# Sharing out the normalisation at the end of a graph-attention kernel

**Trace summary.** One profiled execution on the slowest core, in us unless ns is written; L12 is line 12 of the kernel. 1 busy time (PEld: TensorE's weight loads), 2 busy tenths in 40 slices (PEclk: granted clock), 3 DMA queues, 4 the chain that ended last, 5 costly groups with the idle time before them and its releaser, 6 DMA issues.

```text
span 711.0 us, 13034 instructions
## 1 busy us (share of the span) xinstructions
PE 555.3 (78%) x2823; PEld 400.6 (56%) x2823; DVE 513.2 (72%) x1450; ACT 351.5 (49%) x1177; POOL 413.2 (58%) x464
## 2 busy tenths in 40 slices
PE   9999999993387686867887677777878797887570
PEld 6988999991254454545555454454555455554340
DVE  7956231112479878888899878887878888888985
ACT  5544445544035454544645536454555536645532
POOL 0000100004777777777777777777777777777892
PEclk9999999996569999999999999999999889999885
DMA  7078969965757675766666766666766777674013
GB/s 240 1 297 320 317 244 328 361 245 142 190 142 193 186 195 158 188 190 195 184 165 196 192 190 177 171 192 185 198 172 174 191 191 187 174 190 117 24 58 124
DMA packets 76211, 134.84 MB, mean 190 GB/s; under 512 B 43736, under 2 KB 50941, under 8 KB 72962
## 3 DMA queue, kind: packets, MB, share of 16 engines
q1 hardware_dynamic: 55764, 76.68, 33.4%
q0 software_dynamic: 19120, 55.38, 30.1%
q10 hardware_dynamic: 1248, 1.93, 0.8%
HBM read 100.84 MB, written 33.11 MB: 188 GB/s over the span
## 4 chain that ended last, share of the span: by engine, by line
PE 28%; POOL 25%; issue 23%; DVE 10%; DMA 9%; ACT 2%; DVEq 1%; POOLq 1%; ACTq 0%; SPq 0%
POOL G L552 25%; PE psH L618 15%; DMA G<-table,idx 6%; PE psH L776 6%; PE psE L618 4%; DVE M L1353 3%; DMA xf<-in_xT 2%; POOLq L548 1%; DVE accW L1372 1%; DVE ohT L1270 1%; DVE st L1397 1%; PE psH L640 1%; PE psE L738 1%; PE psX L728 1%; DVE msd L1280 1%
## 5 line engine op out<-in xcount | busy, mean ns | idle before, releaser
L552 POOL DMA_INDIRECT G<-table,idx x391 | 374.5, 958 | 203.1 <-issue 110.4
L776 PE MATMUL psH<-M,onehot 128*128 128x264 f32 x880 | 256.4, 421 | 70.2 <-DVE M L1353 68.1
L776 PEld LDWEIGHTS psH<-M,onehot 128*128 128x128 f32 x880 | 165.6, 203 | 121.0 <-issue 52.4
L894 ACT ACTIVATE apart<-iota_f,negslot 128x128 f32<-128x128 f32 x440 | 152.0, 393 | 6.7 <-DMA table<-hbuf 3.0
L1353 DVE TENSOR_TENSOR M<-G,psH 128x528 f32<-128x528 f32 x220 | 151.3, 695 | 0.4 <-PE psH L767 0.4
L1372 DVE TENSOR_TENSOR accW<-psH,accW 128x264 f32 x220 | 94.5, 430 | 36.3 <-PE psH L776 27.8
L902 ACT ACTIVATE onehot<-apart 128x256 f32<-128x256 f32 x220 | 88.2, 401 | 8.9 <-PE psH L776 8.9
L934 ACT COPY ssx<-G 128x16 f32 x220 | 29.9, 204 | 102.9 <-POOLq L543 80.3
L728 PE MATMUL psX<-ohT,sdw 128*64 128x256 bf16 x660 | 62.8, 297 | 17.2 <-DMA sdw<-sdst_d 12.2
L618 PE MATMUL psH<-WSh,xh 128*128 128x448 f32 x192 | 71.1, 370 | 0.9 <-ACT hbuf L847 0.9
L847 ACT COPY hbuf<-psH 128x448 f32<-128x448 f32 x88 | 47.1, 538 | 48.5 <-PE psH L618 48.3
(11 more groups left out here) (189 smaller groups left out, 593.3 us busy)
## 6 DMA issues: line engine op xcount, KB each, us to landing
table<-hbuf SPq DMA_DIRECT2D x22, 1088.0 KB, 6.1
drow<-dst_d SPq DMA_DIRECT2D x22, 640.0 KB, 6.3
sdw<-sdst_d SPq DMA_DIRECT2D x220, 48.0 KB
typ<-typ_d SPq DMA_DIRECT2D x44, 160.0 KB
G<-table,idx POOLq DMA_INDIRECT x391
msk<-mask_d SPq DMA_DIRECT2D x22, 160.0 KB
xres<-in_x SPq DMA_DIRECT2D x6, 512.0 KB
xf<-in_xT SPq DMA_DIRECT2D x4, 640.0 KB, 7.0
```

What stands on the lines that cost most here:

```text
L552: nc.gpsimd.indirect_dma_start(G[:, g % RING, t, :], None, table, bass.IndirectOffsetOnAxis(ap=idx[:, g, t:t + 1], axis=0)).then_inc(gath[ ...
L776: mm = nc.tensor.matmul(psP[s % 2][:, 0:ROW], onehot[:, s % HOTS, t, :], M[:, s % MSGS, t, :], start=t == 0, stop=t == T - 1)
L894: a_ = nc.scalar.activation(apart[:, s % 2, t, :], iota_f[:, :], ACT.Abs, bias=negslot[:, s, t:t + 1])
```

**Timings so far.**

| | us |
|---|---|
| median of 3 runs (713.15 to 714.65) | 713.85 |
| the profiled execution | 712.73 |
| its span | 711.0 |
| VectorE busy | 513.2 (72%) |
| TensorE busy | 555.3 (78%) |
| GpSimd busy | 413.2 (58%) |
| ScalarE busy | 351.5 (49%) |
| GpSimd begins its last gather | 658.87 |
| VectorE begins the first message of the last batch | 674.70 |
| VectorE ends the last merge | 693.24 |
| the last shift is made, and the last blocks' results begin | 701.94 |

**Reference program.**

```python
h_all = einsum('nf,rof->rno', x, W)                 # one table row for each node and type
h_src, h_dst = h_all[edge_type, src], h_all[edge_type, dst]
scores = leaky_relu(h_src . attn_src + h_dst . attn_dst, 0.2)   # by edge and head
amax = maximum(segment_max(scores, dst), 0.0)
w = exp(scores - amax[dst])
w = w / (segment_sum(w, dst) + 1e-12)[dst]
out = segment_sum(h_src * w[..., None], dst)
y = x + out
result = (y - mean(y)) / sqrt(var(y) + 1e-5)        # over the 256 features of a node
```

**Modification.** VectorE divides the first five blocks and adds x to them in the last batch of the loop, one block in each of the steps 1 to 5 (before, GpSimd did it after the last gather). ScalarE takes mean and variance of blocks 0 to 11, each in two passes with an accumulated output, three of its five pieces ahead of or between its copies of the last scores; VectorE keeps blocks 12 to 24. GpSimd does two blocks of the second piece ahead of reporting its last three gathers, takes roots in four pieces (18 blocks instead of 15), and applies those of blocks 14 to 17. The root of the last seven blocks is a Sqrt on ScalarE, a reciprocal and one Newton step on VectorE. In the last batch the rise of the maxima is computed behind the differences instead of ahead of them. TensorE does five matmuls whose result nobody reads ahead of the last weights. ScalarE stores its last four blocks in two pieces.

```diff
@@ -58,13 +58,15 @@
 
 OP, OT, OE, OG = 125, 4, 500, 100
 
-PARTS = [(0, 5), (5, 5), (10, 5), (15, 3), (18, 3), (21, 2), (23, 2)]
-FINAL = 15
-OUTS = [(0, 5), (5, 5), (10, 5)]
-BY_ACT, BY_POOL, BY_DVE = (15, 4), (19, 2), (21, 4)
-CHAIN, LATE = 6, 8
-MAGIC = 0x5F3759DF
-NEWTON = 3
+PARTS = [(0, 5), (5, 5), (10, 3), (13, 2), (15, 3), (18, 3), (21, 2), (23, 2)]
+FINAL = 18
+OUTS = [(0, 5), (5, 4), (9, 5), (14, 4)]
+BY_ACT, BY_DVE = (18, 4), (22, 3)
+ACT_STATS = 12
+OWN = PARTS[0][1]
+CLOCK = 5
+ACT_PARTS = [(0, 2), (2, 3), (3, 5), (5, 9), (9, 12)]
+CHAIN, LATE, SOON = 6, 8, 2
 assert LANES * 2 == GROUPS and NB * B == STEPS and FULL == LANES - 1 and OP * OT == OE and OE * OG == E
 
 
...
+        alpha_of = lambda b: alpha[:, :] if b < NB - 1 else psC[:, 80:80 + H]
@@ -451,15 +455,15 @@
             def store_out(w0, n):
                 sp.dma_start(out[w0 * P:(w0 + n) * P, :].rearrange("(w p) f -> p w f", p=P), xres[:, w0:w0 + n, :]).then_inc(o_st, 16)
 
-            for w0, n in OUTS:
+            for w0, n in OUTS[0:3]:
                 sp.wait_ge(o_act, w0 + n)
                 store_out(w0, n)
+            sp.wait_ge(o_pool, OUTS[3][1])
+            store_out(*OUTS[3])
             sp.wait_ge(o_dve, BY_DVE[1])
             store_out(BY_DVE[0], BY_DVE[1] - 1)
             for lo, hi in ((0, TAIL_SPRAY), (TAIL_SPRAY, TAIL)):
                 sp.dma_start(out[(WINDOWS - 1) * P + lo:(WINDOWS - 1) * P + hi, :], xres[lo:hi, WINDOWS - 1, :]).then_inc(o_st, 16)
-            sp.wait_ge(o_pool, BY_POOL[1])
-            store_out(*BY_POOL)
             sp.wait_ge(o_st, 16 * (len(OUTS) + 5))
 
 
@@ -519,6 +523,8 @@
             pool.nop(nofuse=True).then_inc(edges_ok, 1)
 
 
+            nc.gpsimd.memset(neghalf[:, :], -0.5).then_inc(consts, 1)
+            nc.gpsimd.memset(epsc[:, :], LN_EPS).then_inc(consts, 1)
             pool.wait_ge(rec_out, 16)
             pool.wait_ge(gcol_made, 1)
             pool.nop(nofuse=True)
@@ -553,19 +559,17 @@
                                                  bass.IndirectOffsetOnAxis(ap=idx[:, g, t:t + 1], axis=0)).then_inc(gath[g % FLIGHT], 16)
                 if g >= BEHIND:
                     arrived(g - BEHIND)
-            for g in range(GROUPS - BEHIND, GROUPS):
-                arrived(g)
-
-
-            def normalise(c):
+
+            def normalise(c, lo=0, hi=WINDOWS):
 
                 w0, n = PARTS[c]
+                w0, n = w0 + lo, min(n, hi) - lo
                 pool.wait_ge(rd_made, c + 1)
                 for w in range(w0, w0 + n):
                     a = accW[:, w, :, 0:D]
                     nc.gpsimd.tensor_tensor(a, a, rden[:, w, :].unsqueeze(2).to_broadcast([P, H, D]), ALU.mult).then_inc(y_made, 1)
                 for w in range(w0, w0 + n):
-                    pool.wait_ge(y_made, w + 1)
+                    pool.wait_ge(y_made, w + 1 - OWN)
                     x_ = xres[:, w, :].rearrange("p (h d) -> p h d", h=H)
                     nc.gpsimd.tensor_tensor(x_, accW[:, w, :, 0:D], x_, ALU.add).then_inc(ysum_made, 1)
 
@@ -573,27 +577,33 @@
 
                 w0, n = OUTS[c]
                 ws = slice(w0, w0 + n)
-                pool.wait_ge(mv_made, w0 + n)
-                nc.gpsimd.tensor_scalar(vare[:, ws], mv[:, ws, 1], 1.0, LN_EPS, ALU.mult, ALU.add).then_inc(var_made, 1)
-                nc.gpsimd.tensor_scalar(nmean[:, ws], mv[:, ws, 0], -1.0, 0.0, ALU.mult, ALU.add).then_inc(var_made, 1)
-                pool.wait_ge(var_made, 2 * c + 2)
-                nc.gpsimd.tensor_tensor(rstd[:, ws], vare[:, ws], neghalf[:, ws], ALU.pow).then_inc(pow_made, 1)
-                pool.wait_ge(pow_made, c + 1)
+                if w0 < ACT_STATS:
+                    pool.wait_ge(part_made, 2 * min(w0 + n, ACT_STATS) + c + 3)
+                if w0 + n > ACT_STATS:
+                    pool.wait_ge(mv_made, w0 + n - ACT_STATS)
+                nc.gpsimd.tensor_scalar(vare[:, ws], mv[:, ws, 1], 1.0, LN_EPS, ALU.mult, ALU.add).then_inc(pow_steps, 1)
+                nc.gpsimd.tensor_scalar(nmean[:, ws], mv[:, ws, 0], -1.0, 0.0, ALU.mult, ALU.add).then_inc(pow_steps, 1)
+                pool.wait_ge(pow_steps, 3 * c + 2)
+                nc.gpsimd.tensor_tensor(rstd[:, ws], vare[:, ws], neghalf[:, ws], ALU.pow).then_inc(pow_steps, 1)
+                pool.wait_ge(pow_steps, 3 * c + 3)
                 nc.gpsimd.tensor_tensor(shift[:, ws], nmean[:, ws], rstd[:, ws], ALU.mult).then_inc(dev_made, 1)
 
-            nc.gpsimd.memset(neghalf[:, :], -0.5).then_inc(neghalf_set, 1)
-            pool.wait_ge(neghalf_set, 1)
-            normalise(0)
-            normalise(1)
+            normalise(1, 0, SOON)
+            for g in range(GROUPS - BEHIND, GROUPS):
+                arrived(g)
+            pool.wait_ge(consts, 6)
             roots(0)
+            normalise(1, SOON, PARTS[1][1])
             normalise(2)
             normalise(3)
+            normalise(4)
             roots(1)
-            normalise(4)
             normalise(5)
             roots(2)
-            pool.wait_ge(shift_made, 1)
-            for w in range(BY_POOL[0], BY_POOL[0] + BY_POOL[1]):
+            normalise(6)
+            roots(3)
+            pool.wait_ge(dev_made, len(OUTS))
+            for w in range(OUTS[3][0], OUTS[3][0] + OUTS[3][1]):
                 nc.gpsimd.tensor_scalar(xres[:, w, :], xres[:, w, :], rstd[:, w:w + 1], shift[:, w:w + 1], ALU.mult, ALU.add).then_inc(o_pool, 1)
 
 
@@ -758,6 +768,11 @@
                 pe.wait_ge(crossS_made, b + 1)
                 pe.wait_ge(bump_made, 2 * b + 2)
                 nc.tensor.matmul(psAl, ohB[:, :], riseD[:, :], start=True, stop=True).then_inc(al_mm, 1)
+
+            def keep_clock():
+
+                for _ in range(CLOCK):
+                    nc.tensor.matmul(psX[0][96:128, 0:STEPS], ident[:, 0:32], win[:, :], start=True, stop=True)
 
             def turn_weights(b):
                 pe.wait_ge(w_made, b + 1)
@@ -800,6 +815,7 @@
                         if i == 0:
                             if b == NB:
                                 spread_open(b - 1)
+                                keep_clock()
                             turn_weights(b - 1)
                             spread_rise(b - 1)
                         sums((b - 1) * B + i)
@@ -911,7 +927,7 @@
                 act.wait_ge(al_mm, b + 1)
                 if b >= 1:
                     act.wait_ge(acc_scaled, b)
-                nc.scalar.activation(alpha[:, :], psAl, ACT.Exp, scale=-1.0).then_inc(al_made, 1)
+                nc.scalar.activation(alpha_of(b), psAl, ACT.Exp, scale=-1.0).then_inc(al_made, 1)
 
             def weights(b):
                 act.wait_ge(dif_made, b + 1)
@@ -933,6 +949,28 @@
                     slot = nc.scalar.snap(s_regs[i], min_val=0, max_val=RING - 1)
                     c_ = nc.scalar.copy(ssx[:, :, i * H:(i + 1) * H], G[:, ds(slot, 1), :, ROW:TROW].rearrange("p a t c -> p (a t) c"))
                 c_.then_inc(ssx_made, 1)
+
+            def finish(w0, n):
+                for w in range(w0, w0 + n):
+                    nc.scalar.activation(xres[:, w, :], xres[:, w, :], ACT.Identity, bias=shift[:, w:w + 1], scale=rstd[:, w:w + 1]).then_inc(o_act, 1)
+
+            spent = drow[:, (NB - 2) % 2, :].bitcast(F32)
+
+            def act_statistics(c):
+
+                w0, w1 = ACT_PARTS[c]
+                act.wait_ge(y_dve, 2 * min(w1, OWN))
+                if w1 > OWN:
+                    act.wait_ge(ysum_made, w1 - OWN)
+                act.wait_ge(oht, (NB - 1) * B)
+                for w in range(w0, w1):
+                    if w:
+                        act.wait_ge(part_made, 2 * w + c)
+                    nc.scalar.activation(spent[:, 0:F], xres[:, w, :], ACT.Identity, scale=1.0 / (16 * F), accum_out=part[:, w:w + 1]).then_inc(part_made, 1)
+                    act.wait_ge(part_made, 2 * w + c + 1)
+                    nc.scalar.activation(spent[:, F:2 * F], xres[:, w, :], ACT.Square, bias=part[:, w:w + 1], scale=-1.0 / 16, accum_out=mv[:, w, 1:2]).then_inc(part_made, 1)
+                act.wait_ge(part_made, 2 * w1 + c)
+                nc.scalar.activation(mv[:, w0:w1, 0], part[:, w0:w1], ACT.Identity, scale=16.0).then_inc(part_made, 1)
 
             for s_, n in stored(WINDOWS):
                 act.wait_ge(s_, n)
@@ -949,35 +987,43 @@
             for b in range(NB + 1):
                 for i in range(B):
                     if b < NB:
+                        if b == NB - 1 and i in (3, 4, 5):
+                            act_statistics(i - 3)
                         if i == 4:
                             scores_of(b, 0, 6)
                         if i == 5:
                             scores_of(b, 6, B)
                         if i == 6:
                             keep_logits(b)
+                        if b == NB - 1 and i == 9:
+                            act.wait_ge(dev_made, 1)
+                            finish(*OUTS[0])
                         if i == 9:
                             weights(b)
```

(120 more changed lines are left out.)

**Effect.** Change in run time: +0.14%.

| | before | after |
|---|---|---|
| median of 20 runs, us | 712.99 | 713.85 |
| range, us | 712.25 to 714.65 | 712.79 to 716.72 |
| profiled execution, its span, us | 712.73, 711.0 | 713.01, 711.4 |

The ratio after to before is 1.0014, 95% interval 1.0007 to 1.002: the kernel became about 1 us slower, where 3.6 us less were forecast.

What follows compares the result with a forecast made beforehand. VectorE was taken to set the pace after the last gather. Terms +4.0 -1.7 -0.6 -1.8 -1.0 -1.3 -1.3 -0.5 summed to -4.2 us, taken as -3.6: 710.2 us, range 707.7 to 713.0.

Steps and rivals of the forecast that it cites:

- the scan moves by 4.0 us: Start of the last chain: the scan at 664.05 moves to about 668, behind VectorE's five blocks and GpSimd's two.
- VectorE's five blocks: Last loop batch: two products for each of five blocks, 0.8 us a block, 4.0 us added, some 3.2 seen.
- ScalarE was nearly full: Whole forecast: ScalarE and GpSimd nearly full, some wait will show, so -3.6 us taken instead of -4.2.
- GpSimd's two early blocks delay the report of the last gathers: Before the scan: GpSimd does two blocks, about 0.6 us an operation, before it reports the last gathers.
- The sentence on the other side: Last scores 2 us later, TensorE at half clock, VectorE waiting for GpSimd's last blocks: about 714.5 us; slower 0.06.
- behind the loop three statistics fewer save 1.3 us, the root 1.3 us: Behind the loop: three statistics fewer save 1.3 us; root from 13 steps to six and a ScalarE Sqrt, 1.3 us.
- 2.3 us were expected to go: Scan to first message: rise and companions 1.7 us off the chain, five statistics with aggregates net about 0.6 us.
- where I had 1.7: After the scan: rise and companions move behind the differences, into the wait for the weights, 1.7 us off the chain.
- 2.8 us were expected: Last ten steps: four statistics fewer, 1.8 us, and extra matmuls keeping TensorE from half clock, 1.0 us.
- fewer statistics (1.8): Last ten steps: four statistics of 0.45 us leave, saving 1.8 us.
- the clock (1.0): First sums of the last batch: extra matmuls should keep TensorE from half clock, saving 1.0 us.
- The tail of stores: End of kernel: last stores hold seven blocks instead of ten, one store fewer last in the queue, 0.5 us.

**Why the prediction was wrong.**

The forecast was 710.2 us (707.7 to 713.0), 3.6 us under the kernel before as its first three runs gave it (713.85 us). Measured in twenty runs each were 713.85 us against 712.99, ratio 1.0014 (1.0007 to 1.002). Counted from VectorE's first messages of the last loop batch, the span grew from 58.61 to 59.70 us.

**The main cause: ScalarE's queue.** The changed kernel lets ScalarE take the statistics of blocks 3 and 4 ahead of copying the last scores, and the last batch's maxima need those scores. VectorE then waited 3.82 us ahead of its scan. With only that order turned round, copies first, the wait was 0.29 us and the kernel took 709.61 us, ratio 0.9966 (0.9952 to 0.9979) to the kernel before. So about 2.4 us of the 3.6 that had been forecast were there, and one order in one queue had taken them away.

**The step that failed: "the scan moves by 4.0 us".** It moved by 6.84 us. What I had put first in it was right: VectorE's five blocks cost about 3.2 us seen; with the scores copied first the stretch up to the scan was 14.96 us against 11.66, 3.3 us more. What I left out was a second path to the same scan. I wrote that ScalarE was nearly full and took 0.6 us for it as a lump, instead of walking through its queue. The order can be read from the diff alone: ScalarE's first piece can't begin until VectorE's second block is done, and the third stands ahead of the copies. In the trace after, a pass took some 0.6 us with two passes a block, 2.5 us for the third piece; the copies began at 668.35, when VectorE had been free since 666.4, and TensorE, idle for 3.83 us until then, made the logits at half clock, 1.14 us where 0.67 were enough when they came on time. Against the better order the copies began 3.0 us later, counted from the first messages, and the logits took 0.5 us longer: together the 3.5 us that this order gave back.

**The wrong suspect.** I held that GpSimd's two early blocks delay the report of the last gathers. No wait for the report shows: with it moved ahead of those blocks alone the kernel took 713.3 us, ratio 1.0014, and on top of the better order of ScalarE it left the stretch from the first messages at 56.33 us against 56.32 (medians 710.48 and 709.61 us, with overlapping intervals). The sentence on the other side (ScalarE's statistics and GpSimd's two blocks hold the scores back, TensorE falls to half clock, VectorE waits for GpSimd's last blocks, 714.5 us) had all of it but GpSimd's two blocks; I gave a slower kernel a chance of 0.06.

**The second step that failed: "behind the loop three statistics fewer save 1.3 us, the root 1.3 us".** From the last merge to the last shift the time went from 8.65 to 8.81 us. VectorE's work did shrink, and then it waited 1.78 us for GpSimd, which had lost five blocks of normalisation but had two pieces of roots ahead of its last two blocks. With the power in those two pieces replaced by a product (0.20 us for 1.03 and 1.18, those roots not computed) the wait was gone, the stretch took 7.05 us and the kernel 711.8 us, ratio 0.9986 (0.9977 to 0.9995). With both this and the order of ScalarE it took 708.65 us, ratio 0.9945 (0.9929 to 0.9961): two separate losses that add. Even then the stretch saves 1.6 us and not 2.6. Of the two terms the root was near (from 2.66 us before the change to 1.67 after it); the other was too large, as VectorE's product and sum over two blocks, 0.66 and 0.69 us before, took 1.00 and 1.05 us in that run while GpSimd worked.

**Terms that held, and how well.** From the scan to the first message 2.3 us were expected to go and 1.65 went. TensorE's half clock in this stretch doesn't explain what is missing: with the scores copied on time its clock was 1.00 there, and the stretch took 9.07 us, not less than the 8.92. In that run the differences were done 7.04 us behind the scan, against 8.28 before the change, 1.2 us less where I had 1.7. Behind them the rise and its two companions took 0.56, 0.71 and 0.59 us, and ScalarE began the exponentials of the weights 1.06 us late, behind the results of five blocks. So the first message came 2.03 us after the differences, hardly sooner than the 2.29 before. No run shows what another order would give there; as VectorE waited only 0.24 us ahead of that message, it can't be much while the rise stands where it does.

In the last ten steps 2.8 us were expected and 2.34 went; but I split it wrongly between fewer statistics (1.8) and the clock (1.0). The first three steps took 5.83 us before the change, 4.02 after it, and 5.86 with the extra matmuls left out (and ScalarE's better order kept); the other seven took 12.80, 12.27 and 12.48 us. So in these executions the clock was worth 1.8 us and the four statistics some 0.3 to 0.5. In the medians the gain by those matmuls is not certain: without them the kernel took 710.48 us, and two kernels that have them and the better order took 709.61 and 710.48 us. The tail of stores gained 1.9 us, where 0.5 were expected: less is stored last, seven blocks and not ten, and three blocks take VectorE 1.06 us where four took 1.80. No run takes these apart.

**What the profile named first.** The Trainium skill, "Perfetto Trace Analysis", section "Optimization Strategy", advises to look on the engine that sets the pace for the gaps between its operations and to find the semaphore that each waits on. The trace agrees: two gaps on VectorE, 3.82 and 1.78 us, led to both losses, but the first one named TensorE, and only one step further back, where TensorE itself had waited 3.83 us for ScalarE's copies, stood ScalarE.

**What to carry to other kernels.**

When work moves to an engine that is half idle, walk through that engine's queue in order and ask of each thing that another engine waits for what now stands ahead of it. ScalarE's share was 51% after the change, and two blocks in the wrong place still cost 3.5 us on the path. Put the copies that feed the next chain first and the work with slack behind them, and check the same on the engine at the end: removing work from the engine that sets the pace gains nothing beyond the point where the next engine's queue delivers.

**What the hardware showed that I had not expected.**

- A pass of ScalarE with an accumulated output is two instructions in the trace, the ACTIVATE of 0.40 to 0.51 us and a read of the accumulator of 0.19 us. With the two passes a block cost ScalarE 1.17 us (four blocks from 682.44 to 687.12), against about 0.44 us on VectorE (0.35 us of bn_stats and 0.09 us of bn_aggr in a row of blocks).
- GpSimd's power is costly even on five numbers a partition: 1.18 to 1.21 us, and 1.03 us on four, against 0.20 us for the product of the same shape that took its place.
- The switch to the Sqrt table took 1.28 us, off the path, and nothing followed it: ScalarE's load began at 691.27 and the next ACTIVATE at 692.56. The Trainium skill, "ScalarE: Activation LUTs", section "What ACT_TABLE_LOAD costs", gives about 1283 ns for the load, which this trace confirms, and a drain of some 1380 ns on top, which it doesn't show: the operation ahead of the load ended at 691.25, 0.02 us before it. The measurement decides here.
- VectorE and GpSimd took longer in rows where both worked out of SBUF. VectorE's sum over two blocks took 1.14 us beside GpSimd's two products; before the change it took 0.69, and there GpSimd's small shift beside it took 0.69 us instead of 0.20. GpSimd's two products took 1.63 us beside that sum, and 1.19 beside VectorE's messages (from 679.12), which read one of their two inputs from PSUM. The Trainium skill, "SBUF — State Buffer", section "SBUF: two separate sides", says that the two share a pair of ports with an exclusive lock, which a VectorE operation with two SBUF inputs takes against a GpSimd operation that reads SBUF; these rows fit that, without proving the lock.
